# A layer norm folded into weights: the second MLP fed with unnormed tokens in an eight-core hybrid kernel

## Chip, cores and metric

The kernel runs on all 8 cores of one Trainium2 chip. Each core takes one image of 16 x 16 = 256 tokens with 96 channels, in two halves of 128 tokens, and no core waits for another. The metric is device time in microseconds of the slowest core; the figure of a kernel is the median of its runs.

## What is computed

Four layers follow one another: a Fourier block with an MLP, a convolution block with an MLP, attention with a binarised feed-forward network, and attention with a mixture of four experts. The change sits in the second. Its reference, cut to that part:

```python
mixed = _layernorm(mixed, on_g, on_b)
x = x + (mixed @ w_out + b_out)
h2 = _layernorm(x, n2_g, n2_b)          # (x - mean) * rsqrt(var + eps) * g + b
m = jax.nn.gelu(h2 @ w1 + b1, approximate=False) @ w2 + b2
return x + m
```

`w1` is 96 x 384 and `w2` 384 x 96. Since the mean and the scale belong to a token and `g` and `b` to a channel, `h2 @ w1` equals `r * (x @ (centre(g * w1))) + b @ w1`, where `r` is the token's rsqrt(var + eps) and centring takes the mean over channels out of the product.

## The kernel before

Each engine has one instruction stream written out by hand, and semaphores order them; there is no loop over tiles and no planner. What is done in which order on an engine is the order of the lines of its block: `sp` issues all loads at the start in one queue, `pe` is TensorE (matmuls, transposes, fillers), `act` ScalarE, `dve` VectorE, `pool` GpSimd. An engine that waits for a semaphore holds everything behind it.

A norm (lines 862 to 881) goes over four engines. VectorE takes statistics and moments of each half (lines 869, 872). GpSimd raises the variance to the power of -0.5 (`rstd_of`, line 1223). VectorE writes `normed` (line 880). TensorE transposes each half to channels on partitions (`turn`, line 341). ScalarE copies half 0 and VectorE half 1 out of PSUM, with the norm's gain and bias as the scale and bias of the copy (`turned_half`: line 731 and line 891; into the convolution's image, lines 727 and 888). The norms have names: L1A opens the second layer, L1M is the one inside it, L1B stands ahead of its MLP, A2 ahead of the next attention. `NORM_WAIT` (line 76) gives the number of fillers, matmuls of zeros with 512 columns (`keep_warm`, line 331), that TensorE runs while a norm is under way.

The second layer goes so. After the first MLP's down products (line 382), `turn(L1A)` runs five fillers and two transposes. Then TensorE forms the column sums of the output projection (line 483), two fillers and the convolution (24 instructions, line 493), for which VectorE makes four pieces of the image (line 1002). The mixing products follow (lines 501 and 508), two products with the sums of the binary weights (lines 513 and 514), and the output projection (line 519). VectorE forms `x_mixed`, the layer's new tokens, half by half (line 1042), takes the statistics of norm L1B and adds the MLP's output bias to get X (line 1049). Then `normed`, transposes, the residual X into the bank of the down products (`add_residual`, line 368), and the six up products: three blocks of 128 hidden units times two halves (line 374), of two instructions each. ScalarE applies gelu to each block (line 742, bias `b1`) straight out of PSUM. The down products add up over the blocks (line 382), and norm A2 begins. After its part of norm L1B VectorE centres the binary layer's weights (lines 1060 and 1064), which ScalarE turns into signs after the gelus (lines 807 and 808).

The norm's call on VectorE and the MLP's on TensorE:

```python
norm(L1B, lambda t: x_mixed[:, t, :], to_normed, add_mixed, add_bias)
turned_half(L1B)
...
turn(L1B, (MLP_DOWN, UP_CONV))
mlp_products(1, L1B)
```

Of the kernel before, what the change touches and what calls it, by code (L numbers as in the profile page):

```python
# [17 lines left out]
ALU = mybir.AluOpType  # L18
ACT = mybir.ActivationFunctionType
# [3 lines left out]
HH, WW, C = 16, 16, 96  # L23
P = 128
TOK = HH * WW
HALVES = TOK // P
# [48 lines left out]
NORMS = 9  # L75
NORM_WAIT = {L0B: 3, L1A: 5, L1M: 6, L1B: 5, A2: 3, F2: 0, A3: 4, MO: 5}

TURNS = [L0B, L1A, L1B, A2, F2, A3, MO]

TURNED = [l for l in TURNS if l != L1A]  # L80

UP_XS, UP_L0, UP_CONV, UP_L1, UP_A2, UP_F2, UP_A3 = range(1, 8)
# [11 lines left out]
    "m0": {"w1": HID, "b1": HT, "w2": HT * C},  # L94
    "l1": {"n1_g": 1, "n1_b": 1, "mix": HALVES * TOK, "on_g": 2, "on_b": 2, "w_out": 2 * C,
           "b_out": C, "n2_g": 1, "n2_b": 1, "w1": HID, "b1": HT, "w2": HT * C, "b2": C},
# [19 lines left out]
def build_program(nc):  # L116
# [6 lines left out]
    with ctx:  # L123
        def sb(name, shape, dt=F32):
            return ctx.enter_context(nc.sbuf_tensor(name, shape, dt))

        def sem(name):
            return ctx.enter_context(nc.semaphore(name))
# [55 lines left out]
        scaled_out, column_sums = sb("scaled_out", [C, 2, C]), sb("column_sums", [P, 2, C])  # L184
        x_biased, shift, x_mixed = (sb(n, [P, HALVES, C]) for n in ("x_biased", "shift", "x_mixed"))
        hidden = sb("hidden", [P, NE, HT, TOK])
        q_t, k_t = sb("q_t", [P, 2, TOK]), sb("k_t", [P, 2, TOK])
# [51 lines left out]
        raw_filled, raw_copied, wout_filled = sem("raw_filled"), sem("raw_copied"), sem("wout_filled")  # L239
        out_scaled, sums_filled, sums_copied = sem("out_scaled"), sem("sums_filled"), sem("sums_copied")  # L240
        x_biased_ready, shift_ready, x_mixed_ready = sem("x_biased_ready"), sem("shift_ready"), sem("x_mixed_ready")

# [32 lines left out]
        PIECE_BANKS, PIECE_ORDER = (0, 4, 5, 1), (1, 2, 0, 3)  # L275
        EUP_BANKS, GATE_BANK = 3, 7
        edown_bank = lambda e, t: EUP_BANKS + HALVES * (e % 2) + t

        w_out = part("l1", "w_out", C).rearrange("p (k c) -> p k c", k=2)
        turn_banks = {L0B: MLP_TURN, L1A: (2, 3), L1B: MLP_TURN, A2: (2, 3), F2: (2, 3), A3: (2, 3), MO: (2, 3)}  # L280
        QUP_BANKS, QDOWN_BANK, QSPREAD_BANKS = (6, 7, 0), 1, (5, 3)
# [5 lines left out]

        APART = (L0B, L1A, L1B, A2, F2, A3, MO)
        EARLY = (F2, MO)
        turn_no = lambda l, t: HALVES * TURNS.index(l) + t + 1  # L290
        turned_no = lambda l: TURNED.index(l) + 1

# [32 lines left out]
        def _(pe):  # L325
# [10 lines left out]
            def turn(l, opened=None):  # L336

                keep_warm(NORM_WAIT[l], 0 if l == L0B else idle_bank.get(l, 4))
                for t in range(HALVES):
                    pe.wait_ge(normed_ready, HALVES * l + t + 1)  # L340
# [28 lines left out]

            def mlp_products(m, l):  # L370
                w1, _, w2 = mlp[m]

                def up(k, t):
                    signalled(mm(psum[:, MLP_UP + k, half(t)], w1[:, half(k)], normed_t[:, half(t)], start=True, stop=True),  # L374
                              t, up_filled)

                by_halves(l, UP_FIRST, up, UP_REST)
# [98 lines left out]
            pe.wait_ge(pack_loaded["m0"], 16)  # L476
            mlp_products(0, L0B)

# [37 lines left out]
            for t in range(HALVES):  # L516
# [4 lines left out]
                ins.then_inc(wout_filled, 1)  # L521
            turn(L1B, (MLP_DOWN, UP_CONV))
            mlp_products(1, L1B)

# [194 lines left out]
        def _(act):  # L719
# [19 lines left out]
            def mlp_act(m):  # L739
                for k in range(HT):  # L740
                    act.wait_ge(up_filled, HT * m + k + 1)
                    nc.scalar.activation(hidden[:, 0, k, :], psum[:, MLP_UP + k, 0:TOK], ACT.Gelu,
                                         bias=mlp[m][1][:, k:k + 1]).then_inc(hidden_ready, 1)

# [116 lines left out]
        def _(dve):  # L861
# [184 lines left out]
            def add_bias(halves):  # L1046

                for t in halves:
# [169 lines left out]
        def _(pool):  # L1218
# [7 lines left out]
            def add_bias(l, row, updates):  # L1226

                pool.wait_ge(normed_ready, HALVES * (l + 1))
# [92 lines left out]
def constants():  # L1321
# [20 lines left out]
        "l0": {"idft": f(idft.reshape(PG, KP, TOK).transpose(1, 0, 2).reshape(KP, -1))},  # L1342
        "l1": {"mix": f(mixer.reshape(P, HALVES, TOK).reshape(P, -1))},
        "l3": {"rank": f(np.tile(np.concatenate([j < i, j > i])[None, :], (P, 1)))},
# [72 lines left out]
```

## Time and profile before

| | us |
|---|---|
| median of 3 runs (99.54 to 100.17) | 99.54 |
| profiled execution, device time | 99.74 |
| its span, slowest core (7) | 98.0 |
| spans of the eight cores | 97.3 to 98.0 |
| TensorE busy, of that span | 87.2 |
| VectorE busy | 58.5 |
| ScalarE busy | 41.1 |
| GpSimd busy | 27.0 |

The span goes from the first to the last instruction of a core; device time holds what lies around it too. TensorE's instructions are pipelined, so a busy share is no share of its peak. Rows give start and duration in us from the span's start, and in brackets the idle time of that engine before the instruction and what ended it. PE is TensorE's product, PEld its weight load, DVE is VectorE, ACT ScalarE, POOL GpSimd.

### The profile page before, as it was taken

Reading aid. Unit: us, or ns where it says so; the run is one execution under the profiler, and the core shown is the slowest. Engines: PE = TensorE matmul, PEld = TensorE weight load, DVE = VectorE, ACT = ScalarE, POOL = GpSimd, SP = SyncE. Lnnn points to the kernel's source line nnn. Section 1 sums busy time; section 2 is a strip of 40 time slices with the busy share of each in tenths; the row PEclk is TensorE's granted clock in tenths of the full one; section 3 lists DMA queues with packets and bytes.
Section 4 is the critical chain, followed back from the end, with each engine's and each line's share of the span. In section 5 each row is a group of like instructions: output and inputs, shape, how many; then the busy total and the mean of one; then the engine's idle time right before and its main releaser. Section 6 shows DMA issues by size and latency. Waiting matters only on the chain.

```text
span 98.0 us, 1741 instructions; the slowest of 8 cores (97.3 to 98.0 us)
## 1 busy us (share of the span) xinstructions
PE 87.2 (89%) x621; PEld 61.6 (63%) x621; DVE 58.5 (60%) x202; ACT 41.1 (42%) x123; POOL 27.0 (28%) x58
## 2 busy tenths in 40 slices
PE   5939999999899997999979889799997988999990
PEld 2338464687589875947546656453663643998990
DVE  3419794585655487473994457757479637652141
ACT  4226154033420111863795710750349962456500
POOL 7404799341930353040010030004200204240000
PEclk9995899999999999999999999999999999999999
DMA  1799999983000000000000000000000000000001
GB/s 43 107 272 247 269 390 386 328 281 155 0 3 0 7 0 0 3 0 0 0 0 10 0 0 0 0 0 0 0 0 7 0 0 3 0 0 0 7 0 40
DMA packets 2052, 6.27 MB, mean 64 GB/s; under 512 B 490, under 2 KB 755, under 8 KB 1915
## 3 DMA queue, kind: packets, MB, share of 16 engines
q1 hardware_dynamic: 2025, 6.15, 20.9%
q8 instruction: 5, 0.08, 0.3%
q14 instruction: 4, 0.03, 0.1%
q10 hardware_dynamic: 18, 0.01, 0.0%
HBM read 6.05 MB, written 0.10 MB: 63 GB/s over the span
## 4 chain that ended last, share of the span: by engine, by line
PE 61%; DVE 13%; ACT 11%; DMA 5%; POOL 3%; issue 3%; SPq 0%; POOLq 0%; DVEq 0%
ACT probs L826 10%; PE psum L691 6%; DMA pack_dft_sb<-pack_dft 5%; PE psum L331 4%; PE psum L682 4%; PE psum L493 4%; PE psum L374 3%; POOL rstd L1223 3%; PE psum L578 3%; PE psum L543 3%; DVE normed L880 3%; PE psum L341 3%; PE psum L382 3%; DVE stats L869 2%; PE psum L559 2%
## 5 line engine op out<-in xcount | busy, mean ns | idle before, releaser
L1223 POOL TENSOR_TENSOR rstd<-moments,exponent 128x1 f32<-128x1 f32 x18 | 9.9, 564 | 34.5 <-DVE moments L872 29.0
L331 PE MATMUL psum<-warm 128*64 128x512 bf16 x58 | 17.3, 423 | 1.0 <-POOL warm L1233 1.0
L826 ACT ACTIVATE probs<-psum,nmax 128x128 f32<-128x128 f32 (+1 forms) x24 | 9.7, 444 | 2.6 <-DVE nmax L1081 2.6
L331 PEld LDWEIGHTS psum<-warm 128*64 128x64 bf16 x58 | 6.0, 120 | 7.6 <-issue 3.1
L569 PE MATMUL psum<-ident,probs 128*128 128x128 f32 x36 | 6.6, 291 | 1.6 <-ACT probs L826 1.2
L1081 DVE TENSOR_REDUCE nmax<-psum 128x1 f32<-128x128 f32 (+1 forms) x24 | 6.5, 346 | 1.2 <-PE psum L559 1.2
L737 ACT ACT_TABLE_LOAD x5 | 6.4, 1283 | 1.4 <-PEq L1412 1.4
L854 ACT ACTIVATE hidden<-psum,pack_l_sb 128x256 f32<-128x256 f32 x12 | 5.2, 471 | 3.5 <-PE psum L682 2.0
L569 PEld LDWEIGHTS psum<-ident,probs 128*128 128x128 f32 x36 | 3.7, 140 | 4.4 <-ACT probs L826 4.0
L341 PE MATMUL psum<-ident,normed 128*96 128x128 f32 x14 | 4.3, 310 | 1.9 <-DVE normed L880 1.6
L691 PE MATMUL psum<-pack_l_sb,hidden 128*128 128x96 f32 x48 | 6.0, 275 | 0.0
L691 PEld LDWEIGHTS psum<-pack_l_sb,hidden 128*128 128x128 f32 x48 | 5.8, 192 | 0.2
L1303 POOL COPY rec_wide<-rec 128x128 f32<-128x128 f32 (+1 forms) x4 | 1.1, 264 | 17.0 <-DVE rec L1094 17.0
L1257 POOL TENSOR_TENSOR by_im<-pack_w_sb,spectrum_im 96x576 f32<-96x576 f32 (+1 forms) x4 | 5.0, 1259 | 2.5 <-ACT spectrum_im L760 2.0
L341 PEld LDWEIGHTS psum<-ident,normed 128*96 128x96 f32 x14 | 1.7, 124 | 6.2 <-DVE normed L880 6.2
L1088 DVE COPY probs_t<-psum 128x384 f32<-128x384 f32 x10 | 5.1, 540 | 0.9 <-PE psum L569 0.9
L826 ACT ACTIVATION_READ_ACCUMULATOR probs<-psum,nmax 128x1 f32 x24 | 5.5, 230 | 0.0
L1207 DVE SCALAR_TENSOR_TENSOR X<-psum,gates,X 128x96 f32<-128x96 f32 x8 | 2.4, 316 | 5.1 <-PE psum L691 5.0
L869 DVE BATCH_NORM_STATS2 stats<-psum 128x6 f32<-128x96 f32 x10 | 2.5, 254 | 4.2 <-PE psum L382 2.5
L682 PE MATMUL psum<-normed_t,pack_l_sb 96*128 96x256 f32 x18 | 4.5, 388 | 0.0
L945 DVE TENSOR_TENSOR by_re<-pack_w_sb,psum 104x576 f32<-104x576 f32 (+1 forms) x5 | 4.2, 869 | 0.5 <-DMA pack_w_sb<-pack_w 0.5
L493 PE MATMUL psum<-tap_w,pieces 97*128 97x192 f32 x24 | 4.2, 330 | 0.0
(195 smaller groups left out, 174.1 us busy)
## 6 DMA issues: line engine op xcount, KB each, us to landing
pack_l_sb<-pack_l SPq DMA_DIRECT2D x1, 1754.0 KB, 17.7
pack_l_sb<-pack_l SPq DMA_DIRECT2D x1, 789.5 KB, 11.6
pack_w_sb<-pack_w SPq DMA_DIRECT2D x3, 234.0 KB
pack_l_sb<-pack_l SPq DMA_DIRECT2D x1, 674.5 KB, 13.4
pack_w_sb<-pack_w SPq DMA_DIRECT2D x1, 468.0 KB
pack_l_sb<-pack_l SPq DMA_DIRECT2D x1, 385.0 KB, 9.0
pack_m_sb<-pack_m SPq DMA_DIRECT2D x1, 337.5 KB, 9.7
pack_dft_sb<-pack_dft SPq DMA_DIRECT2D x1, 295.0 KB, 5.3
```

What stands on the lines that cost most here:

```text
L331: mm(psum[0:WARM, bank, :], warm[:, :], warm[:, :].unsqueeze(1).broadcast_to([P, 512 // WARM, WARM]), start=True, stop=True)
L341: nc.tensor.transpose(psum[0:C, turn_banks[l][t], 0:P], normed[:, t, :], ident).then_inc(turn_filled, 1)
L493: ins = mm(psum[:, PIECE_BANKS[k], 0:INNER], pieces[:, k, dy:dy + HH, :].rearrange("p y x -> p (y x)"), tap_w[:, k, dy, :], start=(dy == 0 ...
L569: ins = nc.tensor.transpose(psum[:, PROBS_TURN[h], half(n)], probs[:, h, half(n)], ident)
L682: mm(psum[:, n % EUP_BANKS, 0:TOK], e_w1[:, e, half(k)], normed_t[:, :], start=True, stop=True).then_inc(eup_filled, 1)
L691: ins = mm(psum[:, edown_bank(e, t), 0:C], hidden[:, e, k, half(t)], e_w2[:, e, k, :], start=(k == 0), stop=(k == HT - 1))
L737: nc.scalar.activation(idle[:, 1:2], idle[:, 0:1], f)
L826: ins = nc.scalar.activation(probs[:, h, cols], psum[:, SCORE_BANKS[h], cols], ACT.Exp, bias=nmax[:, t, h:h + 1], accum_out=prob_sums[:, t ...
L854: nc.scalar.activation(hidden[:, e, k, :], psum[:, n % EUP_BANKS, 0:TOK], ACT.Gelu, bias=e_b1[:, e, k:k + 1]).then_inc(ehidden_ready, 1)
L1081: ins = nc.vector.tensor_reduce(nmax[:, t, h:h + 1], psum[:, SCORE_BANKS[h], cols], AX.X, ALU.max, negate=True)
L1088: nc.vector.tensor_copy(probs_t[:, h, :], psum[:, PROBS_TURN[h], 0:BLOCKS]).then_inc(probs_dve, 1)
L1223: nc.gpsimd.tensor_tensor(rstd[:, l, t:t + 1], moments[:, l, t, 1:2], exponent[:, t:t + 1], ALU.pow).then_inc(rstd_ready, 1)
```

## The change

For the second layer's MLP, norm L1B is no longer applied to the tokens. On TensorE, behind the first MLP's down products, a new `centred_mlp` multiplies a scaled centring matrix (I - 1/96, sent with package l1, scaled by the gain on ScalarE) with `w1` into centred weights, and `w1` with the norm's bias into three columns, which VectorE adds to `b1`. ScalarE copies the centred weights out of PSUM. Three of the five fillers ahead of the transposes for L1A go (`NORM_WAIT`).

Later, `raw_mlp_up` transposes `x_mixed` itself, and ScalarE copies both halves. The up products use centred weights and raw tokens. The scale `r` of each token is spread over all partitions with a transpose, per half, and ScalarE copies that too into `mixed_r`. VectorE multiplies each block of up products with `mixed_r`, and gelu reads the result from SBUF. Statistics, moments and `rstd` stay; `normed`, its transposes and turned halves go; the five fillers ahead of them become one. The residual moves behind the up products, the centring of the binary weights ahead of the multiplies.

```diff
-NORM_WAIT = {L0B: 3, L1A: 5, L1M: 6, L1B: 5, A2: 3, F2: 0, A3: 4, MO: 5}
+NORM_WAIT = {L0B: 3, L1A: 2, L1M: 6, A2: 3, F2: 0, A3: 4, MO: 5}
...
+            def centred_mlp():
+
+                pe.wait_ge(centre_scaled, 1)
+                mm(psum[0:C, W1_BANK, 0:HID], centre_g[:, :], mlp[1][0], start=True, stop=True)
+                for k in range(HT):
+                    ins = mm(psum[:, B1_BANK, k:k + 1], mlp[1][0][:, half(k)], affine[L1B][1], start=True, stop=True)
+                ins.then_inc(w1_filled, 1)
+
+            def raw_mlp_up():
+
+                def turn_mixed(t):
+                    pe.wait_ge(x_mixed_ready, t + 1)
+                    nc.tensor.transpose(psum[0:C, MRAW_BANKS[t], 0:P], x_mixed[:, t, :], ident).then_inc(mraw_filled, 1)
+
+                def spread_r(t):
+                    pe.wait_ge(rstd_ready, HALVES * L1B + t + 1)
+                    bank, cols = MR_SPOTS[t]
+                    nc.tensor.transpose(psum[:, bank, cols], rstd[:, L1B, t:t + 1].broadcast_to([P, P]), ident
+                                        ).then_inc(mr_filled, 1)
+
+                def up(k, t):
+                    signalled(mm(psum[:, MLP_UP + k, half(t)], w1_c[:, half(k)], mixed_raw[:, half(t)], start=True, stop=True),
                               t, up_filled)
...
+                turn_mixed(0)
+                keep_warm(1, 5)
+                turn_mixed(1)
+                pe.wait_ge(mraw_copied, 1)
+                for k in range(HT):
+                    up(k, 0)
+                spread_r(0)
+                pe.wait_ge(mraw_copied, 2)
+                for k in range(HT - 1):
+                    up(k, 1)
+                spread_r(1)
+                up(HT - 1, 1)
+                add_residual(MLP_DOWN, UP_CONV, start=True)
...
-            mlp_products(0, L0B)
+            mlp_up(L0B)
+            mlp_down(0)
+            centred_mlp()
...
+            pe.wait_ge(w1_centred, 1)
+            pe.wait_ge(b1_ready, 1)
...
+                    if m:
+                        act.wait_ge(up_scaled_ready, k + 1)
+                        nc.scalar.activation(hidden[:, 0, k, :], up_scaled[:, k, :], ACT.Gelu, bias=b1_c[:, k:k + 1]
+                                             ).then_inc(hidden_ready, 1)
...
+            nc.scalar.activation(centre_g[:, :], part("l1", "centre", C), ACT.Copy, scale=affine[L1B][0]).then_inc(centre_scaled, 1)
+            act.wait_ge(w1_filled, 1)
+            nc.scalar.activation(w1_c[:, :], psum[0:C, W1_BANK, 0:HID], ACT.Copy).then_inc(w1_centred, 1)
             turned_half(L1A)
...
-            turned_half(L1B)
+            for t in range(HALVES):
+                act.wait_ge(mraw_filled, t + 1)
+                nc.scalar.activation(mixed_raw[:, half(t)], psum[0:C, MRAW_BANKS[t], 0:P], ACT.Copy).then_inc(mraw_copied, 1)
+            for t, (bank, cols) in enumerate(MR_SPOTS):
+                act.wait_ge(mr_filled, t + 1)
+                nc.scalar.activation(mixed_r[:, half(t)], psum[:, bank, cols], ACT.Copy).then_inc(mr_copied, 1)
             mlp_act(1)
...
+            dve.wait_ge(w1_filled, 1)
+            nc.vector.tensor_tensor(b1_c[:, :], psum[:, B1_BANK, 0:HT], mlp[1][1], ALU.add).then_inc(b1_ready, 1)
...
-            norm(L1B, lambda t: x_mixed[:, t, :], to_normed, add_mixed, add_bias)
-            turned_half(L1B)
+            for t in range(HALVES):
+                add_mixed(t)
+                nc.vector.bn_stats(stats[:, L1B, t, 0:6], x_mixed[:, t, :]).then_inc(stats_ready, 1)
+                dve.wait_ge(stats_ready, HALVES * L1B + t + 1)
+                nc.vector.bn_aggr(moments[:, L1B, t, :], stats[:, L1B, t, :]).then_inc(moments_ready, 1)
+            add_bias(range(HALVES))
...
+            dve.wait_ge(mr_copied, HALVES)
+            for k in range(HT):
+                dve.wait_ge(up_filled, HT + k + 1)
+                nc.vector.tensor_tensor(up_scaled[:, k, :], psum[:, MLP_UP + k, 0:TOK], mixed_r[:, :], ALU.mult
+                                        ).then_inc(up_scaled_ready, 1)
```

## Rows read from the trace of the kernel before

**Rows 1.** Head of the page: span and instructions of the slowest core.
```profile
span 98.0 us, 1741 instructions; the slowest of 8 cores (97.3 to 98.0 us)
```
**Rows 2.** View of the cores: span, mean granted TensorE clock (1.000 is 2.4 GHz).
```profile
core 0: 97.3 us, clock 1.000
...
core 7: 98.0 us, clock 0.983
```
**Rows 3.** Chain of waits, 25.6 to 34.6: start, us on the chain, what.
```profile
25.67 0.32 PE psum L341
25.99 0.87 PE psum L483 x8
...
27.40 4.10 PE psum L493 x24
...
32.87 1.73 PE psum L508 x8
```
**Rows 4.** Chain of waits, 35.5 to 40.3.
```profile
35.57 0.33 DVE x_mixed L1042
...
37.45 0.25 DVE normed L880
...
38.60 1.65 PE psum L374 x12
```
**Rows 5.** Timeline, 23.8 to 27.4: start, us, engine, line, out<-in, count, [idle before].
```profile
23.83 1.27 PE L331 MATMUL psum<-warm 128*64 128x512 bf16 x5
...
25.56 0.46 ACT L727 ACTIVATE image<-psum,pack_l_sb 96x128 f32<-96x128 f32 x1 [2.62 <-issue]
...
26.10 0.41 DVE L888 TENSOR_SCALAR image<-psum,pack_l_sb 96x128 f32<-96x128 f32 x1 [0.48 <-PE psum L341]
...
26.78 0.62 PE L331 MATMUL psum<-warm 128*64 128x512 bf16 x2
```
**Rows 6.** Timeline, weight loads of lines 513 to 519.
```profile
34.22 0.41 PEld L513 LDWEIGHTS psum<-qsum,ones 96*128 96x128 f32 x2
...
34.77 1.04 PEld L519 LDWEIGHTS psum<-scaled_out,mixed_t 96*128 96x128 f32 x8
```
**Rows 7.** Timeline, 36.3 to 40.9.
```profile
36.33 0.29 DVE L1042 SCALAR_TENSOR_TENSOR x_mixed<-psum,rstd,shift 128x96 f32<-128x96 f32 x1
...
37.23 0.63 POOL L1223 TENSOR_TENSOR rstd<-moments,exponent 128x1 f32<-128x1 f32 x1 [0.17 <-DVE moments L872]
...
38.96 0.54 DVE L1060 TENSOR_TENSOR centred<-pack_l_sb,qmean 96x380 f32<-96x380 f32 x1
39.42 0.58 DVE L1064 TENSOR_TENSOR centred<-pack_l_sb,qmean 128x95 f32<-128x95 f32 x3
39.62 1.21 ACT L742 ACTIVATE hidden<-psum,pack_l_sb 128x256 f32<-128x256 f32 x3 [1.06 <-PE psum L374]
```
**Rows 8.** Groups of ScalarE and VectorE, shapes apart: busy us, mean ns, idle before.
```profile
L742 ACT ACTIVATE hidden<-psum,pack_l_sb 128x256 f32<-128x256 f32 x3 | 1.2, 475 | 1.1 <-PE psum L374 1.1
...
L733 ACT ACTIVATE normed_t<-psum 96x128 f32<-96x128 f32 x4 | 1.1, 274 | 7.3 <-PE psum L341 7.3
...
L846 ACT ACTIVATE qh<-qy,qscale 128x256 f32<-128x256 f32 x2 | 1.0, 510 | 0.1
...
L1129 DVE TENSOR_REDUCE qpart<-psum 128x1 f32<-128x256 f32 x3 | 1.1, 421 | 0.6 <-PE psum L642 0.6
L1140 DVE TENSOR_SCALAR qy<-psum,qtop,qlow 128x256 f32<-128x256 f32 x2 | 1.0, 536 | 0.0
L1107 DVE TENSOR_TENSOR o_t<-psum,rec_t 128x128 f32<-128x128 f32 x4 | 1.0, 286 | 2.8 <-PE psum L578 2.8
...
L1213 DVE TENSOR_TENSOR X<-psum,X 128x192 f32<-128x192 f32 x1 | 0.4, 357 | 0.3 <-PE psum L705 0.3
```
**Rows 9.** Windows: us, busy time of PE, PEld, DVE, ACT, POOL, granted clock, DMA.
```profile
4.66:6.56 1.90, 0.00 (x0) 0.00 (x1) 0.39 (x2) 0.02 (x1) 0.22 (x1) 1.00 0.80 255
...
7.50:10.50 3.00, 3.00 (x15) 2.22 (x14) 2.60 (x5) 1.95 (x5) 1.41 (x1) 0.50 1.00 250
```

More of the change, by code:

```diff
@@ L75 @@
 NORMS = 9
-NORM_WAIT = {L0B: 3, L1A: 5, L1M: 6, L1B: 5, A2: 3, F2: 0, A3: 4, MO: 5}
-TURNS = [L0B, L1A, L1B, A2, F2, A3, MO]
+NORM_WAIT = {L0B: 3, L1A: 2, L1M: 6, A2: 3, F2: 0, A3: 4, MO: 5}
+TURNS = [L0B, L1A, A2, F2, A3, MO]
 TURNED = [l for l in TURNS if l != L1A]
+RAW = (L1B,)
+NORMED = [l for l in range(NORMS) if l not in RAW]
 UP_XS, UP_L0, UP_CONV, UP_L1, UP_A2, UP_F2, UP_A3 = range(1, 8)
@@ L94 @@
     "m0": {"w1": HID, "b1": HT, "w2": HT * C},
-    "l1": {"n1_g": 1, "n1_b": 1, "mix": HALVES * TOK, "on_g": 2, "on_b": 2, "w_out": 2 * C,
+    "l1": {"centre": C, "n1_g": 1, "n1_b": 1, "mix": HALVES * TOK, "on_g": 2, "on_b": 2, "w_out": 2 * C,
            "b_out": C, "n2_g": 1, "n2_b": 1, "w1": HID, "b1": HT, "w2": HT * C, "b2": C},
@@ L185, in build_program @@
         x_biased, shift, x_mixed = (sb(n, [P, HALVES, C]) for n in ("x_biased", "shift", "x_mixed"))
+        centre_g, w1_c, b1_c = sb("centre_g", [C, C]), sb("w1_c", [C, HID]), sb("b1_c", [P, HT])
+        mixed_raw, mixed_r, up_scaled = sb("mixed_raw", [C, TOK]), sb("mixed_r", [P, TOK]), sb("up_scaled", [P, HT, TOK])
         hidden = sb("hidden", [P, NE, HT, TOK])
@@ L240, in build_program @@
         out_scaled, sums_filled, sums_copied = sem("out_scaled"), sem("sums_filled"), sem("sums_copied")
+        centre_scaled, w1_filled, w1_centred, b1_ready = sem("centre_scaled"), sem("w1_filled"), sem("w1_centred"), sem("b1_ready")
+        mraw_filled, mraw_copied, mr_filled, mr_copied = sem("mraw_filled"), sem("mraw_copied"), sem("mr_filled"), sem("mr_copied")
+        up_scaled_ready = sem("up_scaled_ready")
         x_biased_ready, shift_ready, x_mixed_ready = sem("x_biased_ready"), sem("shift_ready"), sem("x_mixed_ready")
@@ L276, in build_program @@
         EUP_BANKS, GATE_BANK = 3, 7
+        W1_BANK, B1_BANK = 5, 4
+        MRAW_BANKS, MR_SPOTS = (2, 3), ((4, half(0)), (2, half(2)))
         edown_bank = lambda e, t: EUP_BANKS + HALVES * (e % 2) + t
         w_out = part("l1", "w_out", C).rearrange("p (k c) -> p k c", k=2)
-        turn_banks = {L0B: MLP_TURN, L1A: (2, 3), L1B: MLP_TURN, A2: (2, 3), F2: (2, 3), A3: (2, 3), MO: (2, 3)}
+        turn_banks = {L0B: MLP_TURN, L1A: (2, 3), A2: (2, 3), F2: (2, 3), A3: (2, 3), MO: (2, 3)}
         QUP_BANKS, QDOWN_BANK, QSPREAD_BANKS = (6, 7, 0), 1, (5, 3)
@@ L286, in build_program @@
         QH_PIECES = ((0, half(0)), (0, half(1)), (1, slice(0, TOK)), (2, slice(0, TOK)))
-        APART = (L0B, L1A, L1B, A2, F2, A3, MO)
+        APART = (L0B, L1A, A2, F2, A3, MO)
         EARLY = (F2, MO)
+        normed_no = lambda l, t: HALVES * NORMED.index(l) + t + 1
         turn_no = lambda l, t: HALVES * TURNS.index(l) + t + 1
@@ L339, in turn @@
                 for t in range(HALVES):
-                    pe.wait_ge(normed_ready, HALVES * l + t + 1)
+                    pe.wait_ge(normed_ready, normed_no(l, t))
                     nc.tensor.transpose(psum[0:C, turn_banks[l][t], 0:P], normed[:, t, :], ident).then_inc(turn_filled, 1)
@@ L368, in add_residual, with mlp_up @@
                     mm(psum[:, bank + t, 0:C], ident, X[:, t, :], start=start, stop=False)
-            def mlp_products(m, l):
-                w1, _, w2 = mlp[m]
+            def mlp_up(l):
                 def up(k, t):
-                    signalled(mm(psum[:, MLP_UP + k, half(t)], w1[:, half(k)], normed_t[:, half(t)], start=True, stop=True),
-                              t, up_filled)
-                by_halves(l, UP_FIRST, up, UP_REST)
+                    signalled(mm(psum[:, MLP_UP + k, half(t)], mlp[0][0][:, half(k)], normed_t[:, half(t)], start=True,
+                                 stop=True), t, up_filled)
+                by_halves(l, UP_FIRST, up, UP_REST)
@@ L379, in mlp_products, with mlp_down @@
+            def mlp_down(m):
+                w2 = mlp[m][2]
                 for k, t in [(k, t) for k in range(HT - 2) for t in range(HALVES)] + [
@@ L521, in _ @@
                 ins.then_inc(wout_filled, 1)
-            turn(L1B, (MLP_DOWN, UP_CONV))
-            mlp_products(1, L1B)
+            raw_mlp_up()
+            mlp_down(1)
             def masks(u):
@@ L740, in mlp_act @@
                 for k in range(HT):
-                    act.wait_ge(up_filled, HT * m + k + 1)
-                    nc.scalar.activation(hidden[:, 0, k, :], psum[:, MLP_UP + k, 0:TOK], ACT.Gelu,
-                                         bias=mlp[m][1][:, k:k + 1]).then_inc(hidden_ready, 1)
+                    if m:
+                        act.wait_ge(up_scaled_ready, k + 1)
+                        nc.scalar.activation(hidden[:, 0, k, :], up_scaled[:, k, :], ACT.Gelu, bias=b1_c[:, k:k + 1]
+                                             ).then_inc(hidden_ready, 1)
+                    else:
+                        act.wait_ge(up_filled, k + 1)
+                        nc.scalar.activation(hidden[:, 0, k, :], psum[:, MLP_UP + k, 0:TOK], ACT.Gelu,
+                                             bias=mlp[m][1][:, k:k + 1]).then_inc(hidden_ready, 1)
             act.dma_start(pack["taps"][:, :], pack_d["taps"]).then_inc(pack_loaded["taps"], 16)
@@ L1226, in add_bias @@
             def add_bias(l, row, updates):
-                pool.wait_ge(normed_ready, HALVES * (l + 1))
+                pool.wait_ge(normed_ready, normed_no(l, HALVES - 1))
                 pool.wait_ge(x_updated, HALVES * updates)
@@ L1342, in constants @@
         "l0": {"idft": f(idft.reshape(PG, KP, TOK).transpose(1, 0, 2).reshape(KP, -1))},
-        "l1": {"mix": f(mixer.reshape(P, HALVES, TOK).reshape(P, -1))},
+        "l1": {"centre": f(np.eye(C) - 1 / C), "mix": f(mixer.reshape(P, HALVES, TOK).reshape(P, -1))},
         "l3": {"rank": f(np.tile(np.concatenate([j < i, j > i])[None, :], (P, 1)))},
```

## The prediction

> **What bounds the kernel now.** Read the page's head first: the profiled execution took 99.74 us, 98.0 of it span on the slowest core [rows 1], so 1.74 lie around it; the median of the runs is 99.54, 0.2 lower. The sum below is made against 99.74 and carried over to the median as a difference. Over 1%, one us, is about what a measurement of this kernel can tell from no change. The view of the cores comes next [rows 2]: core 7 is the longest and has the lowest mean clock; its span serves here.
>
> Then the chain of waits, in the two stretches that the diff touches. From 25.67 to 27.40 it runs on TensorE without a hole [rows 3]: the second transpose for L1A, the eight column sums of line 483, the two fillers (products that keep TensorE busy), the convolution. The start of the convolution is so set by where TensorE's own queue stands when the second transpose goes. From 35.57 to 40.25 the chain is the second MLP's entry [rows 4]: x_mixed, statistics, the update of X, normed, transpose, six up products (12 instructions, 1.65). Between x_mixed of half 0 and the first up product lie 3.03 us, mostly of the norm. That is what the change goes around.
>
> **Cost: the preparation.** It goes where five fillers stood [rows 5], from 23.83. Those five took until about 24.90 to issue (1.27 for five, 0.62 for two: 0.217 apart). The second transpose went at 25.67, because its normed half came then; so TensorE has room until 25.67. The new queue: one 384-column product of two instructions, and three one-column products of two instructions each, then two fillers. Instructions with 192 columns moving are 0.171 apart, with 256 columns 0.216 (lines 493 and 508, [rows 3]); 384 columns make 0.306, so 0.61 for two. The one-column instructions are held by their weight loads: lines 513 and 514, five columns moving, are four in 0.55 [rows 6], 0.138 each; line 483 gives 0.109 each [rows 3] for 96 columns. Six take 0.65 to 0.83. Preparation 1.26 to 1.44, two fillers 0.43, the first transpose's load 0.12: the second transpose can go at 25.64 to 25.82. So the convolution is 0 to 0.15 late. I take 0.10, nearer the five-column rows, which are the most alike. The Trainium skill's page "TensorE: Matmul & The Clock Gate", section "LDWEIGHTS (loading the stationary operand)", says that a load's time goes by its columns alone, columns over 1.2 in ns, whatever the rows used; this speaks against sending single columns through TensorE. By it, an estimate, six loads of 128 columns are 0.64, the preparation ends in time and the convolution isn't late; by the five-column rows it is 0.15 late.
>
> What waits behind it: on ScalarE, idle for 2.62 before line 727 [rows 5], centre_g fits into the hole and is out before 23.83; the copy w1_c waits for the last one-column product (about 25.4) and, with 384 columns against 0.47 for 256 on line 742, takes some 0.57, until 26.0, where the first transpose is only then through: image half 0 ends near 26.45. Image half 1 on VectorE, at 26.10 to 26.51 before, moves by the same 0.10 and stays the later one. If that cover were gone, image half 0 would push the convolution one for one. b1_c on VectorE sits in the 0.48 that it waits before line 888. The package l1 grows by 48 KB, and l2 and l3 land some tenths later. ScalarE waits for l1 well before, and line 727 shows no DMA as its releaser, so this costs nothing.
>
> **Gain: the entry without the norm.** In the times of before. x_mixed 0 ends at 35.90; its transpose goes at 35.95 and ScalarE copies it until 36.57. Half 1 is out at 36.62 [rows 7]; its transpose runs 36.68 to 37.00, the copy (0.27, line 733, [rows 8]) until 37.30. TensorE takes half 0's three up products behind the transpose's load: 36.81, six at 0.138 (1.65 over 12, [rows 4]), to 37.63. Then the spread of scale 0, 0.13, then four instructions of half 1 to 38.31, then the spread of scale 1, which has its result 0.33 later, at 38.64. GpSimd has this scale at 37.86 [rows 7], so no wait there. ScalarE copies it: 0.27, 38.93. VectorE waits on this copy; nothing but the three multiplies and the next norm is queued behind. It has no normed and no turned half to do, so the centring of the signs, 38.96 to 40.00 before [rows 7], starts at 37.45 and is done at 38.49: hidden. A multiply out of PSUM with 128 columns takes 0.286, with 192 columns 0.357 [rows 8]; 256 make 0.43. First multiply 38.96 to 39.39, first gelu at 39.42 against 39.62: 0.20 earlier. Gelus come 0.37 apart (1.21 for three of 0.475, [rows 7, 8]), multiplies 0.34 apart (line 1129), so the gelus set the pace. Reading SBUF, a gelu of 256 columns takes 0.51 (line 846) and not 0.475, so the last ends at 40.67 against 40.83. The down products and all behind them come 0.16 earlier.
>
> What is late next is so not the norm but the copy of the second scale, which stands on TensorE behind ten up instructions. Bounds: if a multiply costs 0.54, as the two-scalar operation of line 1140, they come 0.45 apart, the last ends at 40.40 and its gelu at 40.94: 0.11 later than before. If the second scale never held anything, the first multiply could go once up product 0 of half 1 is out, at 38.15, the gelu at 38.62: 1.00 earlier at most.
>
> The products are as many as before. The residual's four instructions move behind the up products, into the hole of some 0.8 us before the first gelu ends, where they are hidden. GpSimd does what it did. ScalarE gains four small copies and two preparations and loses one turned half.
>
> Sum: 0.10 late at the convolution, 0.16 early at the second MLP: 0.06 less. 99.68 for the profiled execution, 99.5 for the median. The likeliest case by itself, with 0 to 0.15 late and 0.05 to 0.3 early, is 99.2 to 99.7.
>
> **Rivals.**
> Full gain: the scale comes in time, the entry is 1.00 shorter, less the 0.10: 98.6. For it: the norm's 3.03 us on the chain [rows 4]. Against it: the order on TensorE puts the second spread behind ten instructions. 0.07.
> The multiply takes the norm's place: 0.54 each, 0.11 later, with 0.10 at the convolution 0.2: 99.75. For it: line 1140; against it: two rows of a multiply with one tensor. 0.15.
> The preparation blocks TensorE (the slower side): each of its eight instructions runs alone, as the lone transpose at 25.67 does with 0.32, and the two wide ones have 0.18 more. That is 2.92, the second transpose goes at 27.30, 1.63 late, less 0.16: 101.0. It decides from 1.29 on: each tenth over that delays the convolution by a tenth. For it: behind this queue stand the transposes, the image and w1_c's copy, all on the chain. Against it: [rows 6], products with few columns that overlap. 0.05.
> The clock falls: seven fillers of 512 columns go, and TensorE idles some 0.7 before the first down product. In this trace it idled from 4.66 to 6.56 with nothing running and ran at half clock, 1.2 GHz, from 7.5 to 10.5 [rows 9]; core 0, at full clock in the mean, has a span 0.7 shorter [rows 2]. That price gives 100.2, 1.5 lost in 3 us of dense products 101.0. Against it: the pauses to come are each under half of that one, with products on both sides. 0.06.
>
> **How the numbers follow.** Forecast 0.67, the rivals 0.07, 0.15, 0.05, 0.06. Faster by over 1% (below 98.5) is half of the full gain, 0.04; slower by over 1% (above 100.5) most of the blocked preparation, half of the clock and a little for what isn't seen, 0.09; the same 0.87. The range from 98.6 to 100.3 takes in the forecast, the full gain, the slower multiply and the small clock fall; the blocked preparation stays out.
>
> **What would show it.** Second transpose for L1A at 25.65 to 25.85, convolution at 27.3 to 27.5. Seven fillers fewer. First multiply with ScalarE's copy of the second scale as its releaser, 0.43 long; gelus 0.37 apart and 0.51 long, the first some 0.1 earlier than 39.62. Clock 1.00 from 36 to 44. Wrong if the first gelu is over 0.4 away from that, if the preparation is over 1.6 long, or if the clock falls.

## The result, and the profile after

The change runs in 99.3 us (median of 15 runs, 99.1 to 99.74), the kernel before in the same comparison in 99.91 (15 runs, 99.46 to 101.3). The ratio is 0.9947, with a 95% interval of 0.9931 to 0.9964: 0.53 us less, between 0.36 and 0.69. The forecast was 99.5 and no change that can be told; the time stayed within 1%, but the gain is larger than the 0.06 of the forecast's sum. That 99.3 lies so near to 99.5 is luck in part: the forecast started from 99.54 for the kernel before, which took 99.91 here; on the base of 99.54 the ratio gives 99.0. In some executions one core or a few take about 2 us longer than the others; those more than 1.5% above the fastest of their kernel are left out of the medians, ratios and mean spans from here on.

The page of the profiled execution (99.31 us), its head and the fillers' group (busy us, mean ns | idle before):

```profile
span 97.5 us, 1755 instructions; the slowest of 8 cores (96.8 to 97.5 us)
...
L342 PE MATMUL psum<-warm 128*64 128x512 bf16 x51 | 16.5, 443 | 1.0 <-POOL warm L1312 1.0
```

Core 7 is again the slowest, and its span went from 98.0 to 97.5 [rows 1]. 51 fillers are left of 58. The chain of waits of that core, in the two stretches that the change touches (start, us on the chain, what):

```profile
23.73 0.65 PE psum L392 x2
24.38 0.56 PE psum L394 x6
24.94 0.55 PE psum L342 x2
25.49 0.35 PE psum L352 x2
25.84 0.87 PE psum L536 x8
26.71 0.55 PE psum L342 x2
27.26 4.10 PE psum L548 x24
...
36.53 0.31 PE psum L401
36.85 0.67 PE psum L410 x6
37.52 0.11 PE psum L406
37.63 0.45 PE psum L410 x4
38.08 0.12 PE psum L406
...
38.22 0.29 ACT mixed_r L871
...
38.53 0.44 DVE up_scaled L1144
...
38.99 0.52 ACT hidden L798
```

Ahead of the convolution the chain now runs through the preparation (L392, L394), the fillers and both transposes, without a hole: TensorE's own queue sets the second transpose, where in [rows 3, 5] the normed half set it. The convolution starts at 27.26, against 27.40. In the entry of the MLP the chain goes over TensorE (transpose, ten up instructions, two spreads), ScalarE's copy of the second scale and VectorE's multiply. GpSimd, `normed` and the turned halves are no longer on it; of the norm only VectorE's statistics of half 0 are left, which stand between the two x_mixed (35.78 to 36.11 on the chain).

A time from the start of the span mixes the change with where the execution began to wait for its loads, so a comparison needs a mark that both kernels have. VectorE's first statistics of each norm are such marks. On core 7 those of L1A start at 23.39 after and 23.56 before: everything ahead of the change is 0.17 earlier in this execution. The stages between the marks, in us, are means over the 8 cores; from L0B to A2 the cores of one execution agree to 0.01 in each stage, and in the last, long one to 0.08:

| | start to L0B (over the cores) | L0B to L1A | L1A to L1M | L1M to L1B | L1B to A2 | A2 to the last add |
|---|---|---|---|---|---|---|
| before | 17.80 (17.51 to 18.13) | 5.43 | 9.02 | 3.34 | 5.45 | 54.33 |
| after | 17.66 (17.28 to 17.96) | 5.43 | 9.05 | 3.34 | 5.08 | 54.33 |

So the change costs 0.03 at the convolution and gives 0.38 at the second MLP's entry: 0.35 less, a ratio of 0.9965. That is at the edge of the measured interval, just outside it. The other stages are the same. The first column is not the kernel's: it differs by 0.6 to 0.7 between cores of one execution.

The timeline after (start, us, engine, line, out<-in, count, [idle before]), to be read with [rows 5, 7]; times of before are 0.17 later up to the convolution, and 0.14 later in the entry (x_mixed of half 1 at 36.33 and 36.19):

```profile
23.57 0.81 PE L392 MATMUL psum<-pack_l_sb,centre_g 96*96 96x384 f32 x2
24.21 0.72 PE L394 MATMUL psum<-pack_l_sb 96*128 96x1 f32 x6
24.97 0.49 ACT L853 ACTIVATE w_c<-psum 96x384 f32<-96x384 f32 x1 [1.96 <-PE psum L394]
25.77 0.46 ACT L782 ACTIVATE image<-psum,pack_l_sb 96x128 f32<-96x128 f32 x1 [0.31 <-PE psum L352]
25.95 0.41 DVE L956 TENSOR_SCALAR image<-psum,pack_l_sb 96x128 f32<-96x128 f32 x1 [0.44 <-PE psum L352]
...
36.19 0.29 DVE L1112 SCALAR_TENSOR_TENSOR x_mixed<-psum,rstd,shift 128x96 f32<-128x96 f32 x1
...
36.69 0.83 PE L410 MATMUL psum<-mixed_raw,w_c 96*128 96x128 f32 x6
37.09 0.63 POOL L1302 TENSOR_TENSOR rstd<-moments,exponent 128x1 f32<-128x1 f32 x1 [0.17 <-DVE moments L1129]
37.69 0.58 DVE L1138 TENSOR_TENSOR centred<-pack_l_sb,qmean 128x95 f32<-128x95 f32 x3
37.80 0.14 PEld L406 LDWEIGHTS psum<-ident,rstd 128*128 128x128 f32 x1
37.91 0.27 PE L406 MATMUL psum<-ident,rstd 128*128 128x128 f32 x1
38.22 0.28 ACT L871 ACTIVATE mixed_r<-psum 128x128 f32<-128x128 f32 x1 [0.28 <-PE psum L406]
38.53 1.09 DVE L1144 TENSOR_TENSOR up_scaled<-psum,mixed_r 128x256 f32<-128x256 f32 x3 [0.27 <-ACT mixed_r L871]
38.99 1.31 ACT L798 ACTIVATE hidden<-up_scaled,b_c 128x256 f32<-128x256 f32 x3 [0.49 <-DVE up_scaled L1144]
40.86 0.27 DVE L937 BATCH_NORM_STATS2 stats<-psum 128x6 f32<-128x96 f32 x1 [1.24 <-PE psum L433]
```

The second scale leaves GpSimd at 37.72 (37.09 and 0.63), and its spread's weight load begins at 37.80. The margin is 0.08: two chains, the norm's and that of TensorE's queue, end here almost together. The multiply waits 0.27 for ScalarE's copy. The first gelu is at 38.99, the next norm's statistics at 40.86.

### The profile page after: what moved, and what is told of

Its sections match the earlier page's. It is cut to its first block, busy times and chain, and to the rows that moved or that the text cites. A ratio compares the mean times of both kernels' runs of the same rounds, so it can differ in the third digit from the quotient of the medians.

```text
span 97.5 us, 1755 instructions; the slowest of 8 cores (96.8 to 97.5 us)
## 1 busy us (share of the span) xinstructions
PE 88.0 (90%) x624; PEld 62.6 (64%) x624; DVE 58.8 (60%) x203; ACT 42.6 (44%) x128; POOL 27.0 (28%) x58
## 4 chain that ended last, share of the span: by engine, by line
PE 63%; ACT 12%; DVE 12%; DMA 5%; issue 3%; POOL 2%; SPq 0%; POOLq 0%
ACT probs L894 10%; PE psum L746 6%; DMA pack_dft_sb<-pack_dft 5%; PE psum L342 5%; PE psum L737 4%; PE psum L548 4%; PE psum L433 3%; PE psum L633 3%; PE psum L598 3%; PE psum L352 2%; POOL rstd L1302 2%; PE psum L444 2%; DVE normed L948 2%; PE psum L614 2%; PE psum L454 2%
## 5 line engine op out<-in xcount | busy, mean ns | idle before, releaser
L342 PE MATMUL psum<-warm 128*64 128x512 bf16 x51 | 16.5, 443 | 1.0 <-POOL warm L1312 1.0
L342 PEld LDWEIGHTS psum<-warm 128*64 128x64 bf16 x51 | 5.4, 123 | 7.1 <-issue 3.5
L352 PE MATMUL psum<-ident,normed 128*96 128x128 f32 x12 | 3.5, 309 | 1.1 <-DVE normed L948 0.8
L788 ACT ACTIVATE normed_t<-psum 96x128 f32<-96x128 f32 x4 | 1.1, 274 | 7.3 <-PE psum L352 7.3
```

Of the source, the lines that this page charges most:

```text
L342: mm(psum[0:WARM, bank, :], warm[:, :], warm[:, :].unsqueeze(1).broadcast_to([P, 512 // WARM, WARM]), start=True, stop=True)
```

## The experiments

In each, the stage times say most, as they are exact to some hundredths; the ratio of the whole time to the kernel before is given where there are several executions. Theory from here on: the convolution loses 0.03 or less, the entry gains 0.38 since the up products are closer together than was forecast, and nothing else moves.

**The preparation alone.** The kernel before, with the preparation's instructions in and its results unused:

```diff
-NORM_WAIT = {L0B: 3, L1A: 5, ...
+NORM_WAIT = {L0B: 3, L1A: 2, ...
...
             mlp_products(0, L0B)
+            pe.wait_ge(centre_scaled, 1)
+            mm(psum[0:C, W1_BANK, 0:HID], centre_g[:, :], mlp[1][0], start=True, stop=True)
+            for k in range(HT):
+                ins = mm(psum[:, B1_BANK, k:k + 1], mlp[1][0][:, half(k)], affine[L1B][1], start=True, stop=True)
...
```

ScalarE's two operations and VectorE's one for it, the larger package and the waits ahead of the convolution are in as well.

> The kernel before with the preparation alone: centred weights and bias are made as in the change, with two fillers ahead of L1A, and then not used. Theory: the preparation fits into the room to within 0.03 us, so from the statistics of L1A to those of L1M 9.05 us pass and not 9.02, and the time is that of before (ratio 0.998 to 1.002). Rival 1 (the one-column products cost their weight loads in full): 0.15 later. Rival 2 (part of the 0.53 us that the change brought comes from something outside the two stretches, such as the larger package or other addresses): faster than before by 0.1 to 0.2 us, ratio near 0.998, without any stage being shorter.

L1A to L1M took 9.05, 0.03 more than before; 99.95 against 99.79, ratio 1.0021 (1.0004 to 1.0039). The preparation costs next to nothing where it stands. Rival 2, a gain outside the stages from the package or other addresses, did not show. The whole ratio is a little above what the theory allowed: a second place took 0.075 longer, in the second attention (last section).

**The entry alone.** The change without the preparation, with the weights and the bias as they come and five fillers for L1A:

```diff
-NORM_WAIT = {L0B: 3, L1A: 2, ...
+NORM_WAIT = {L0B: 3, L1A: 5, ...
...
-            centred_mlp()
...
-        w1_c[:, half(k)], mixed_raw[:, half(t)]
+        mlp[1][0][:, half(k)], mixed_raw[:, half(t)]
...
-        bias=b1_c[:, k:k + 1]
+        bias=mlp[1][1][:, k:k + 1]
...
```

> The changed kernel without the preparation: five fillers as before, the up products take the plain weights and the plain bias (the norm's mean, gain and bias are left out). Theory: all of the gain is in the entry; from the statistics of L1B to those of A2 5.08 us pass against 5.45 before, and the ratio is that of the change less 0.0003, about 0.995 to 0.997. Rival (the preparation costs more than it shows): 0.1 us or more faster than the change.

The entry took 5.08, the change's own figure, and L1A to L1M 9.02, that of before; 99.48 against 99.79, ratio 0.9972 (0.9943 to 1.0001). The two parts add up: 0.03 and -0.38 here, 0.03 and -0.38 together.

**Five fillers kept beside the preparation**, one execution:

```diff
-NORM_WAIT = {L0B: 3, L1A: 2, ...
+NORM_WAIT = {L0B: 3, L1A: 5, ...
```

> The changed kernel with five fillers ahead of L1A in place of two, behind the preparation. Theory (no room is left there, each tenth goes through): three fillers at 0.217 us make the statistics of L1M 0.63 to 0.65 us later. Rival (the norm's half 1 still ends last): 0.4 us or less.

L1A to L1M took 9.695, 0.65 more than the change. TensorE's products on core 7:

```profile
24.77 1.27 PE L342 MATMUL psum<-warm 128*64 128x512 bf16 x5
25.96 0.42 PE L352 MATMUL psum<-ident,normed 128*96 128x128 f32 x2
```

Three fillers at 0.217 are 0.65, and all of it arrives at the convolution. The change's two fillers fill the room to its end and 0.03 beyond; the preparation is free only because three went.

**No fillers in the two places**, one execution:

```diff
-NORM_WAIT = {L0B: 3, L1A: 2, ...
+NORM_WAIT = {L0B: 3, L1A: 0, ...
...
                 turn_mixed(0)
-                keep_warm(1, 5)
```

> The changed kernel without the two fillers ahead of L1A and without the one between the transposes of x_mixed. Theory: the second transpose of L1A then waits for its normed half as in the kernel before, so 0.03 us at most are won, and the granted clock stays 1.00 from 20 us on. Rival (the fillers hold the clock up): the clock falls to one half behind 24 or 36 us, and the stages behind are 0.5 us or more longer.

L1A to L1M took 9.02 and the entry 5.075. With the two gone the second transpose waits for its data again, as before:

```profile
25.36 0.32 PE L352 MATMUL psum<-ident,normed 128*96 128x128 f32 x1 [0.20 <-DVE normed L947]
```

So the change's 0.03 is the length by which the queue is too long. The granted clock stayed at 1.00 (2.4 GHz) in the two stretches.

**The first half's up products twice**, to weigh one up instruction:

```diff
                 for k in range(HT):
                     up(k, 0)
+                for k in range(HT):
+                    up(k, 0)
```

> The changed kernel with half 0's three up products done twice (six more instructions, same result). It measures the term that the prediction mis-sized. By the spacing that the trace of the changed kernel shows, 0.112 us: first gelu 0.67 us later. By the prediction's 0.138: 0.83 us later. If the scale from GpSimd were what holds the multiply: less than 0.6. The whole comes out later by as much, ratio 1.001 to 1.003.

The entry took 5.75, 0.67 more; 100.1, ratio 1.004 (1.0018 to 1.0061), a little above the 1.001 to 1.003 that was expected, which lies partly in the interval. On core 7:

```profile
36.41 1.50 PE L410 MATMUL psum<-mixed_raw,w_c 96*128 96x128 f32 x12
...
38.20 0.14 PEld L406 LDWEIGHTS psum<-ident,rstd 128*128 128x128 f32 x1
```

Six more instructions cost 0.67, 0.112 each. Twelve in one go take 1.50: eleven times 0.112, and 0.27 for the last one's own length. The 1.65 for the same twelve in [rows 4] holds that length and 0.15 of pauses besides, most of it behind the first one. The step that was read out of it, 0.138, is not their spacing.

**No scale.** The multiply takes a tile of ones, ScalarE does not copy the scales and nothing waits for them:

```diff
-                act.wait_ge(mr_filled, t + 1)
-                nc.scalar.activation(mixed_r[:, half(t)], psum[:, bank, cols], ACT.Copy).then_inc(mr_copied, 1)
...
-            dve.wait_ge(mr_copied, HALVES)
...
-                ... psum[:, MLP_UP + k, 0:TOK], mixed_r[:, :], ALU.mult
+                ... psum[:, MLP_UP + k, 0:TOK], by_ones[:, :], ALU.mult
```

> The changed kernel with the tokens' scale left out: VectorE multiplies by a tile of ones, ScalarE doesn't copy the scales; transposes and spreads stay. This is the bound of the full-gain rival. Theory (the scale of half 1, its spread and copy end last): the multiply starts when the up product of block 0 is out, about 0.6 us earlier, and the ratio falls by 0.006 to about 0.989. Rival (the up products on TensorE end last, the scale is hidden): under 0.1 us earlier.

The entry took 4.72, 0.36 less than the change; 99.13, ratio 0.9933 (0.9908 to 0.9957). That is well short of what was expected. Core 7 shows why:

```profile
37.12 0.61 PE L412 MATMUL psum<-mixed_raw,w_c 96*128 96x128 f32 x4
37.34 0.58 DVE L1137 TENSOR_TENSOR centred<-pack_l_sb,qmean 128x95 f32<-128x95 f32 x3
...
37.84 1.07 DVE L1143 TENSOR_TENSOR up_scaled<-psum,by_ones 128x256 f32<-128x256 f32 x3
```

The first block's up products are done after two of the four instructions at 37.12, near 37.5. The multiply starts at 37.84, with no idle time before it: VectorE was at the centring of the signs until then. Once the scale is gone this centring, put ahead of the multiplies by the change, is what is late next in this trace.

**The second spread earlier**, one execution:

```diff
-                for k in range(HT - 1):
-                    up(k, 1)
-                spread_r(1)
-                up(HT - 1, 1)
+                up(0, 1)
+                spread_r(1)
+                for k in range(1, HT):
+                    up(k, 1)
```

> The changed kernel with the second spread moved ahead of block 1's product of half 1 on TensorE. By the prediction's step (the second scale stands on TensorE behind ten up instructions) it would start two instructions earlier: the multiply 0.22 us earlier. Theory now: GpSimd has the second scale only 0.1 us ahead of its spread, so the norm's own chain (statistics, moments, scale) ends last together with TensorE, and nothing over 0.05 us is won.

The entry took 4.98, 0.10 less than the change: twice what the theory allowed, half of what two instructions of queue would give. On core 7:

```profile
36.62 0.63 POOL L1302 TENSOR_TENSOR rstd<-moments,exponent 128x1 f32<-128x1 f32 x1 [0.17 <-DVE moments L1129]
...
37.30 0.13 PEld L406 LDWEIGHTS psum<-ident,rstd 128*128 128x128 f32 x1
...
37.66 0.28 ACT L871 ACTIVATE mixed_r<-psum 128x128 f32<-128x128 f32 x1 [0.18 <-PE psum L406]
```

Now the spread waits for GpSimd: its load begins 0.05 behind the scale, 0.03 less than in the change. The rest is behind the load: ScalarE's copy follows it by 0.36, against 0.42 where the load lies under earlier up products and the spread's own product has to wait for those. The theory had left out that second part. The norm's chain is the bound in this version, and TensorE's queue no more.

**Gelu out of PSUM**, one execution: the multiply writes its product back to PSUM.

```diff
-nc.vector.tensor_tensor(up_scaled[:, k, :], psum[...], mixed_r[:, :], ALU.mult
+nc.vector.tensor_tensor(psum[:, MLP_UP + k, 0:TOK], psum[...], mixed_r[:, :], ALU.mult
-nc.scalar.activation(hidden[:, 0, k, :], up_scaled[:, k, :], ACT.Gelu
+nc.scalar.activation(hidden[:, 0, k, :], psum[:, MLP_UP + k, 0:TOK], ACT.Gelu
```

> The changed kernel with the multiply writing back into PSUM and gelu reading PSUM. Theory: gelus take 0.475 and not 0.51 us and follow 0.37 and not 0.40 apart, the last ends 0.09 us earlier. Rival (writing PSUM costs VectorE more): multiplies over 0.45 us, and the first gelu starts later by what they gain.

The entry took 4.98, 0.10 less. The groups with shapes apart (busy us, mean ns), first those of the change, then those of this kernel:

```profile
L798 ACT ACTIVATE hidden<-up_scaled,b_c 128x256 f32<-128x256 f32 x3 | 1.3, 501 | 0.5 <-DVE up_scaled L1144 0.5
...
L1144 DVE TENSOR_TENSOR up_scaled<-psum,mixed_r 128x256 f32<-128x256 f32 x3 | 1.1, 418 | 0.3 <-ACT mixed_r L871 0.3
```

```profile
L798 ACT ACTIVATE hidden<-psum,b_c 128x256 f32<-128x256 f32 x3 | 1.2, 472 | 0.5 <-DVE psum L1144 0.5
...
L1144 DVE TENSOR_TENSOR psum<-psum,mixed_r 128x256 f32<-128x256 f32 x3 | 1.1, 426 | 0.3 <-ACT mixed_r L871 0.3
```

A gelu is 29 ns shorter from PSUM, three of them 0.09, and the multiply 8 ns longer. A multiply with both operands in PSUM, which would save ScalarE's copy of the scale, was not tried.

**Both of these together**, beside the change once more, and a third order of the entry. The third keeps gelu out of PSUM; VectorE makes the statistics of both halves ahead of the moments, GpSimd raises both halves in one instruction, and TensorE does both spreads behind ten up instructions:

```diff
+            pool.wait_ge(moments_ready, HALVES * L1B + HALVES)
+            nc.gpsimd.tensor_tensor(rstd[:, L1B, :], moments[:, L1B, :, 1], exponent[:, :], ALU.pow)...
...
+                pe.wait_ge(mraw_copied, 2)
+                up(0, 1)
+                up(1, 1)
                 spread_r(0)
-                pe.wait_ge(mraw_copied, 2)
-                for k in range(HT - 1):
-                    up(k, 1)
                 spread_r(1)
-                up(HT - 1, 1)
+                up(2, 1)
...
```

> The changed kernel with both single edits that shortened the entry: the second spread two instructions earlier, and the multiply written back to PSUM. Theory: they add up, as one acts before the first multiply and the other behind it: from the statistics of L1B to those of A2 4.88 us against 5.08 in the changed kernel, ratio 0.002 below that of the change in the same set. Rival (the multiplies set the pace once the first is earlier): 4.93 or more.

> The changed kernel once more, unchanged, to size the difference of the medians against that of the stages. Theory: only two stages differ (0.025 longer, 0.38 shorter), so the change is worth 0.35 us and the ratio is 0.9965, its interval holding 0.996 to 0.997; the first measured ratio of 0.9947 owed some to the start, which differs between executions by more than that. Rival (something outside the stages is faster as well): 0.9947 again, interval below 0.996.

> The kernel with both edits, and x_mixed and statistics of both halves ahead of the moments on VectorE, one power of two columns on GpSimd for both scales, both spreads behind four instructions of half 1. If the scale's chain (statistics, moments, power, spread, copy) ends last, as now thought, the scale of half 1 comes about 0.2 us earlier and the stage takes 4.75 to 4.85. If TensorE's queue ends last: 4.9 or more, as both spreads stand behind eight up products.

| | median, us | ratio to before (95%) | L1B to A2 | mean span of cores and runs |
|---|---|---|---|---|
| both | 99.61 | 0.9895 (0.9857 to 0.9933) | 4.88 | 97.35 |
| the change again | 99.77 | 0.9894 (0.9845 to 0.9943) | 5.075 | 97.44 |
| third order | 99.7 | 0.9924 (0.9888 to 0.996) | 5.01 | 97.53 |

The two edits add up: 4.88 is 0.20 under the change and 0.57 under before, and this is the best version that was run. By the whole time it is faster than the kernel before in this comparison, and cannot be told from the change: 99.61 against 99.77 in this comparison, with intervals that overlap almost wholly. For the change the rival came out, an interval below 0.996, though its stages in this second trace are those of the first; more of this at the end of the next section. The third order gains nothing over gelu out of PSUM alone (5.01 against 4.98). Core 7 shows what failed:

```profile
37.45 0.74 POOL L1377 TENSOR_TENSOR rstd<-moments,exponent 128x2 f32<-128x2 f32 x1 [1.57 <-DVE moments L1130]
...
38.24 0.43 PE L406 MATMUL psum<-ident,rstd 128*128 128x128 f32 x2
...
38.60 0.45 ACT L871 ACTIVATE mixed_r<-psum 128x128 f32<-128x128 f32 x2 [1.08 <-PE psum L406]
```

One power for two columns takes 0.74, and both spreads and both copies stand behind it in a row.

**The kernel before against itself**, to see what the measurement does with no edit at all:

> The kernel before against itself, to size what a comparison of medians can resolve here. Two measured ratios of the change (0.9947, then 0.9894 in another set) lie below the 0.9965 that its two stages give. If scatter between executions and chips does that, the kernel before against itself can come out at 0.997 or 1.003 too, with the stages equal to 0.01 us and the start (until the first statistics of L0B) differing by 0.2 us or more between profiles. If the comparison is exact, the ratio is 1.000 with an interval of 0.001 to either side, and then the change must be saving about 0.2 us somewhere ahead of the two stages.

99.74 against 99.75, ratio 0.9995 (0.997 to 1.0019), and every stage from L0B on as in the table above, to 0.01. The change's interval lies outside this one. With 0.0025 to either side such a comparison is not exact to 0.001, so it does not show that the change saves anything ahead of its two stages.

## Why the prediction was right in part, and which step failed

**The preparation: right in its size, wrong in what it delays.** From the first wide product at 23.57 to the first filler at 24.87 are 1.30, inside 1.26 to 1.44: 0.65 for the two wide ones (0.61 forecast) and 0.65 for the six one-column ones (0.65 to 0.83). The second transpose was to go at 25.64 to 25.82; it went at 25.57, in the times of before 25.74. That it fell inside is luck in part: the preparation began 0.09 earlier than the fillers had, and from the first filler to the second transpose are 0.70 and not 0.55. Single instructions, first after, then before:

```profile
25.57 0.27 PE L352 MATMUL psum<-ident,normed 128*96 128x128 f32 x1
25.68 0.25 PE L536 MATMUL psum<-pack_l_sb 96*128 96x96 f32 x1
```

```profile
25.67 0.32 PE L341 MATMUL psum<-ident,normed 128*96 128x128 f32 x1 [0.20 <-DVE normed L880]
25.82 0.25 PE L483 MATMUL psum<-pack_l_sb 96*128 96x96 f32 x1
```

The step that failed is that its lateness was to reach the convolution whole. The transpose starts 0.07 later than before (25.74 for 25.67), but it stands directly behind the first one now: it takes 0.27 and not 0.32, and the column sums follow it by 0.11 and not 0.15. So they, and the convolution, are 0.03 late and not 0.10, which lies inside the bounds of 0 to 0.15. Nor had the choice of 0.10 a ground. The 0.138 of the five-column rows is a group's time over its count, and holds a wait behind the last mixing product. Past it, five columns (line 514, before) go 0.11 apart like one column (line 394, after), as two of them span 0.36 and one 0.25:

```profile
34.58 0.36 PE L514 MATMUL psum<-qsum,ones 128*128 128x5 f32 x2
```

```profile
24.58 0.36 PE L394 MATMUL psum<-pack_l_sb 96*128 96x1 f32 x2
...
24.69 0.25 PE L394 MATMUL psum<-pack_l_sb 96*128 96x1 f32 x1
```

By the Trainium skill's page "TensorE: Matmul & The Clock Gate", section "LDWEIGHTS (loading the stationary operand)", a load of 128 columns is an estimated 0.107, six are 0.64, and the convolution is not late. The trace agrees, with 0.11 from one to the next and 0.65 for the six, and of the two readings the page's came nearer to the 0.03.

The cover on ScalarE held: w_c took 0.49 (0.57 forecast), ended at 25.46, and image half 0 ended at 26.23, before half 1 at 26.36. That the preparation blocks TensorE falls with the run of the preparation alone; that each tenth counts once there is no room is shown by the five fillers.

**The entry: the failed step.** The last part of it to come out was rightly named: the copy of the second scale, off TensorE's queue, is the multiply's releaser. It also took what it was said to take (0.28; the multiply 0.42 for 0.43). The size failed. Up products were put 0.138 apart, "1.65 over 12"; they are 0.112 apart, as the doubled ones show. Ten such instructions stand ahead of the second spread, which makes 0.26. The spread's product went at 37.91, 38.05 in the times of before, where 38.31 was forecast; and so everything behind it is 0.26 to 0.29 earlier than said, the first gelu at 39.13 for 39.42. Against 39.62 in [rows 7] it is 0.49 earlier, not 0.20. For the fillers the length of the last one had been taken off properly (0.217 apart); for the up products it had not. The first gelu is 0.29 from the 39.42 of the sum and 0.39 from the "some 0.1 earlier than 39.62" of the prediction's list of signs, which does not agree with its own sum; the limit of 0.4 held narrowly.

Part of this was lost again. Gelus were to come 0.37 apart; out of SBUF they come 0.40 apart ((1.31 - 0.50) over 2). Twice 0.03 is 0.06, so of the 0.29 some 0.22 remain: the statistics for A2 start 0.38 earlier, where 0.16 was forecast.

The Trainium skill's page "VectorE: DVE Perf Modes", section "The TRN2 errata — SBUF-src ops pay a fixed extra latency per instruction", puts a ScalarE operation from SBUF 52 cycles above one from PSUM, an estimated 43 ns at the 1.2 GHz it gives for ScalarE. The trace agrees in the direction, with 29 ns for the same gelu.

**"GpSimd has this scale at 37.86, so no wait there."** This held by 0.08 alone. With up products at their real spacing the norm's chain ends together with TensorE's queue, and the run with the earlier spread shows the norm as the bound at once. The power on GpSimd is therefore still in the way, where the prediction saw 0.45 of room.

**The bound of 1.00.** If the scale never held anything, the gain at the entry was to be up to 1.00. The run without it gives 0.74 (0.38 and 0.36). The prediction's own number would have told: it let the centring of the signs end at 38.49, and then set the multiply at 38.15 on the same engine. That VectorE is what stops it there is read from one trace; no run without the centring was made. So the full gain of 98.6 was a time some 0.25 too low from the start.

**The rivals that fell.** The multiply took 0.42, not 0.54. The clock did not fall: TensorE from 36 to 44 us on core 7 (busy times of PE, PEld, VectorE, ScalarE, GpSimd, then the granted clock):

```profile
36.00:44.00 8.00, 7.04 (x47) 5.17 (x47) 5.38 (x23) 4.92 (x12) 2.26 (x4) 1.00 0.00 1
```

The residual, under the up products' end, cost nothing, as was said.

**What stays open.** The stages give 0.35 less, the comparison 0.53, and the change measured again 0.9894 (0.9845 to 0.9943) of before, some 1 us, an interval in which the 0.9965 of the stages does not lie. The metric is the slowest of eight cores, and when a core starts its first norm varies by 0.6 and more within one execution; the slowest core is then often the one that began last. Mean spans over cores and runs are quieter: after 97.16 in its first comparison, before 97.53 (26 runs), 97.53 and 97.59 (10 and 17 runs, before against itself) in two others; that is 0.37 to 0.43 and agrees with the stages. The spans of before in the first comparison are not on record. Where before had the 97.53 of 26 runs, the preparation alone, the entry alone, the doubled products and the kernel without the scale differ from it by 0.15, -0.21, 0.36 and -0.68, and by their stages (with the 0.075 of the last section) by 0.10, -0.30, 0.32 and -0.71: mean spans hold to about 0.1. But in the comparison with the change again, on another chip, before had 98.00 (16 runs) and the change 97.44. There is no trace of those runs of before, so it is not known whether a stage of it was longer there, or all its starts. Between 0.15 and 0.2 of the measured 0.53 have no stage that they could be put down to.

## What to carry to other kernels

Before a group's time is divided by its count, take off the last instruction's own length, the pauses, and what its first one waited for: the twelve products in 1.65 were 0.112 apart, and so were the five-column ones at "0.138". Work out a "could go at once" bound on each engine in turn, since the part that was just hidden (here the signs' centring) is often what ends last then. Preparing weights on an engine's idle time is free only up to the end of that idle time, and each tenth behind it arrives whole.

## What the runs showed of the hardware

In the two kernels with half of the change each, VectorE's first o_t in the second attention starts 0.08 later behind TensorE's product than before and after, on all cores, though nothing was edited near it. On core 7, the change and the preparation alone:

```profile
79.64 0.49 DVE L1186 TENSOR_TENSOR o_t<-psum,rec_t 128x128 f32<-128x128 f32 x2 [1.38 <-PE psum L633]
```

```profile
80.00 0.49 DVE L1122 TENSOR_TENSOR o_t<-psum,rec_t 128x128 f32<-128x128 f32 x2 [1.46 <-PE psum L588]
```

It adds 0.075 to the whole in those two, and no other run has it. Its cause was not sought. And a power on GpSimd of two columns costs little more than one of a single column: 0.74 (one execution) against 0.56 or 0.63.
